# Encoder norm sums: three of the seven pair additions of one half move from VectorE to accumulating DMAs

### What does this kernel compute?

```python
def _ln(x, g, b):
    m = x.mean(-1, keepdims=True)
    v = ((x - m) ** 2).mean(-1, keepdims=True)
    return (x - m) / jnp.sqrt(v + 1e-05) * g + b

def enc(W1, b1, g, be, W2, b2):
    h = jax.nn.gelu(_ln(x @ W1.T + b1, g, be), approximate=False)
    return (h @ W2.T + b2).reshape(Bsz, N, D)
sr = enc(er_W1, er_b1, er_g1, er_be1, er_W2, er_b2)
si = enc(ei_W1, ei_b1, ei_g1, ei_be1, ei_W2, ei_b2)
# then projections, attention, superposition and the tower, which the change leaves alone
```

### What was edited?

`BY_DMA` holds, for each half, how many pairs are added by DMA. In half 1 the pairs 1, 2 and 3 now are: GpSimd issues for each an accumulating DMA into `acc` and one into `acc2`, each after the one before it into the same tile has landed. VectorE adds the pairs 4 to 7, and waits ahead of pair 4 until all six have landed. ScalarE writes the squares into two buffers in turn, and ahead of the squares 3, 4 and 5 waits for the landing of the squares 1, 2 and 3. There are two such norms, in the first product of g = 1 and of g = 3.

```diff
-        BY_DMA = (0, 0)
+        BY_DMA = (0, 3)
```

### What did one profiled run look like?

The page is one execution under the profiler, slowest core; times in us unless marked ns, Lnnn a source line. Parts: engine busy times, 40 slices in busy tenths (PEclk is TensorE's granted clock), DMA queues, the critical chain, the costliest instruction groups (busy, mean ns, idle before and its releaser), DMA issues. The chain is left out here.

```text
span 3113.5 us, 34372 instructions
## 1 busy us (share of the span) xinstructions
PE 2796.4 (90%) x12152; PEld 2285.7 (73%) x12152; DVE 1951.3 (63%) x2603; ACT 1096.0 (35%) x1567; POOL 656.7 (21%) x648
## 2 busy tenths in 40 slices
PE   7999899999997999799999967999978777767788
PEld 6888688888886888688888856777756656656666
DVE  5477867653787666422222128989838999898254
ACT  3333553234344632222111112333433433333354
POOL 1120113021201130000000000110146666666100
PEclk9999899999999999899999988999989889988899
DMA  8974479887845696443333449999551111122431
GB/s 278 214 221 152 122 189 247 283 234 180 239 158 126 165 254 223 157 188 135 135 151 144 163 142 203 233 226 204 151 183 34 47 40 35 41 98 94 150 108 41
DMA packets 207204, 497.36 MB, mean 160 GB/s; under 512 B 20530, under 2 KB 88114, under 8 KB 193012
## 3 DMA queue, kind: packets, MB, share of 16 engines
q1 hardware_dynamic: 179040, 376.05, 38.8%
q0 software_dynamic: 20848, 71.65, 12.6%
q10 hardware_dynamic: 7204, 48.24, 3.8%
HBM read 372.15 MB, written 98.57 MB: 151 GB/s over the span
## 5 line engine op out<-in xcount | busy, mean ns | idle before, releaser
L51 PE MATMUL enc_acc<-enc_b_hi,enc_w_hi 128*128 128x512 f32 x1792 | 704.3, 393 | 47.7 <-DVE enc_w_lo L574 23.9
L52 PE MATMUL enc_acc<-enc_b_lo,enc_w_hi 128*128 128x512 f32 x1792 | 700.9, 391 | 0.0
L53 PE MATMUL enc_acc<-enc_b_hi,enc_w_lo 128*128 128x512 f32 x1792 | 700.7, 391 | 0.0
L574 DVE TENSOR_TENSOR enc_w_lo<-enc_w_raw,enc_w_hi 128x1024 fp32r<-128x1024 f32 x224 | 299.8, 1339 | 379.2 <-ACT enc_w_hi L454 379.1
L454 ACT ACTIVATE enc_w_hi<-enc_w_raw 128x1024 fp32r<-128x1024 f32 x224 | 236.7, 1058 | 600.4 <-PE enc_acc L53 486.9
L51 PEld LDWEIGHTS enc_acc<-enc_b_hi,enc_w_hi 128*128 128x128 f32 x1792 | 338.9, 189 | 122.1 <-issue 38.6
L52 PEld LDWEIGHTS enc_acc<-enc_b_lo,enc_w_hi 128*128 128x128 f32 x1792 | 339.1, 189 | 71.3 <-issue 1.0
L53 PEld LDWEIGHTS enc_acc<-enc_b_hi,enc_w_lo 128*128 128x128 f32 x1792 | 338.7, 189 | 71.0
L51 PE MATMUL sup_bank<-sup_w_hi,sup_a_hi 128*128 128x512 f32 x512 | 217.3, 424 | 116.6 <-POOL sup_a_lo L1382 95.8
L424 POOL DMA_DIRECT2D enc_w_raw<-in_w_enc x88 | 76.1, 864 | 814.5 <-DMA enc_w_raw<-in_w_enc 807.8
L856 DVE TENSOR_SCALAR proj_stage_d<-proj_acc,proj_b_col 128x512 f32<-128x512 f32 x64 | 43.6, 744 | 289.0 <-PE proj_acc L53 289.0
(11 more groups left out here) (189 smaller groups left out, 5075.0 us busy)
## 6 DMA issues: line engine op xcount, KB each, us to landing
enc_w_raw<-in_w_enc SPq DMA_DIRECT2D x296, 512.0 KB, 4.6
enc_w_raw<-in_w_enc POOLq DMA_DIRECT2D x88, 512.0 KB, 7.4
qkv<-proj_stage_d SPq DMA_DIRECT2D x32, 1024.0 KB, 3.9
attn_kk<-qkv SPq DMA_DIRECT2D x64, 512.0 KB, 17.7
enc_block<-enc_block POOLq DMA_DIRECT2D x48, 512.0 KB, 12.7
qkv<-proj_stage_a ACTq DMA_DIRECT2D x24, 1024.0 KB, 3.9
proj_s_raw<-s SPq DMA_DIRECT2D x18, 1024.0 KB, 7.6
sup_a_raw<-attn SPq DMA_DIRECT2D x68, 256.0 KB, 3.2
```

The lines of the kernel that those rows point to most:

```text
L51: nc.tensor.matmul(out, ah, bh, start=first, stop=False)
L52: nc.tensor.matmul(out, ah, bl, start=False, stop=False)
L53: return nc.tensor.matmul(out, al, bh, start=False, stop=last)
L574: nc.vector.tensor_tensor(w_lo[:, n % WS], in_slot(raw_index(g, p, i)), w_hi[:, n % WS].bitcast(F32), ALU.subtract).then_inc(w_lo_done, 1)
```

### How fast was the old version?

| | |
|---|---|
| median of 3 runs | 3118.96 us (3118.81 to 3120.14) |
| profiled execution, time | 3115.25 us |
| profiled execution, span | 3113.5 us, granted clock 0.955 |
| TensorE busy | 2796.4 us (90%) |
| VectorE busy | 1951.3 us (63%) |
| ScalarE busy | 1096.0 us (35%) |
| GpSimd busy | 656.7 us (21%) |
| software DMA queue (GpSimd's) | 71.65 MB, 12.6% of the DMA engines' span |

### What was expected?

TensorE was taken to wait for VectorE's late bank read; landing at 360 plus 7.5 us let it resume near 367.5, not 369.3: 1.8 us a norm, 3 to 4 in all, giving 3115 us, range 3096 to 3138.

### Faster or slower?

About level: a run takes 0.28% less time than it did.

The changed kernel takes 3110.64 us (median of 10 runs, 3106.41 to 3114.08), the kernel before 3119.11 us (10 runs, 3116.91 to 3120.14): ratio 0.9972, 95% interval 0.9963 to 0.9982, 8.5 us or 0.28% faster. The profiled execution took 3112.06 us, its span is 3110.2 us.

A forecast was written before the change was run, and what follows sets the result against it.

The forecast's parts named there:

- TensorE is held up by VectorE: Second GEMM's first product, again in the fourth: TensorE waits 10.93 us until 369.32 for a bank VectorE reads at 367.89.
- 8 to 14 us a norm would be free: Each norm: without six additions (about 9 us) and two waits for squares, VectorE could be 8 to 14 us earlier.
- two waits of 2.60 us for squares: VectorE's waits for squares in each norm, counted as removed along with the six additions, 2.60 us each.
- The chain's length: Three serial accumulating DMAs per accumulator: from about 324, two at the 12.7 us median, the last near 10.5, landing about 360.
- the price of an addition: VectorE's additions at 1.22 to 2.60 us each; six per norm make about 9 us ahead of pair 4.
- The way to end slower: Links queue at 16 us: landed at 373, TensorE waiting to 380, 11 us more a norm, 3141; slower by over 0.2%: 0.28.
- The best case: All DMA links at 8.5 us, chain done at 350: gain some 9 us a norm, 3100 us.

### Why was the prediction right in its direction, and what the gain really is?

The prediction was 3115 us, 4 us faster; measured were 3110.6 us, 8.5 us faster.

**The main cause.** The change replaces VectorE's six additions per norm by a chain of DMAs that costs about as much, and its gain is that VectorE's collisions with GpSimd now fall largely into the wait for that chain. (A collision: a VectorE instruction of two SBUF operands stands still until a GpSimd subtraction beside it is done.) With GpSimd's subtractions cut to 4 columns the kernel took 3107.6 us with the additions on VectorE and 3107.5 us with them on DMAs: no difference that the runs show. With the subtractions whole it took 3118.6 and 3110.6 us. So the collisions cost the kernel before 11.0 us and the changed one 3.2 us, and that difference of 7.8 us is nearly all of the measured 8.5. In the traces the two stages alone, from TensorE's last short wait ahead of each norm to its resuming, show the same: the collisions cost 10.1 and 3.6 us, a difference of 6.5 out of the 7.7 us by which the change shortens the stages. The other 1.1 us is the chain against the additions, shorter by 1.6 us in one norm and longer by 0.5 in the other. The collisions did not become shorter: in the first norm VectorE's instructions beside subtractions, ahead of the bank read that TensorE waits for, ran 4.8 us over their 1.22 us in the kernel before (3.31, 2.60 and 2.54 us) and 6.6 us in the changed one (6.64 and 2.40 us). In the kernel before all of it stood in line with the work that TensorE waited for. In the changed one the 5.4 us of the first of them stand where VectorE would have waited 6.36 us for a DMA without them.

**That TensorE is held up by VectorE, which comes late to a bank read because it works in program order: right.** In the first norm TensorE's wait for the bank ended at 369.3 us before and at 365.2 after, and with the pairs added by nobody and the subtractions narrow at 357.8, with 5.9 us of waiting left.

**That 8 to 14 us a norm would be free with nothing in the place of the additions: too much.** With the pairs added by nobody the kernel came 8.0 us below the kernel before when the subtractions were narrow (4 columns) in both (4.0 us a norm; 5.4 by the stages in the traces), and 11.9 us when they were whole (6 us a norm; 5.8 by the stages). The upper end counted two waits of 2.60 us for squares as free. They did not come free: with the additions gone and the subtractions narrow VectorE waited 2.35 and 3.49 us at the same places for the high parts of weights, which ScalarE makes right behind those squares.

**The chain's length: the mis-sized term.** The three DMAs in series into one accumulator were set at 12.7, 12.7 and 10.5 us from about 324, the last landing at about 360. In the first norm those of the squares were issued from 322.35, took 12.2, 10.0 and 11.0 us and landed at 356.07. From there to TensorE's resuming the prediction had 7.5 us; it was 9.1, mostly since a third subtraction beside VectorE's first addition behind the landing made that addition 2.40 us long. Together TensorE resumed at 365.2 in place of the forecast 367.5. Counted from its last short wait ahead of each norm it gained 3.4 and 4.3 us where the forecast had 1.8 in each; that is 4.1 of the 4.4 us between 3115 and 3110.6.

**What the prediction left out.** It did not look at GpSimd's subtractions at all, although two of the three VectorE additions in the rows that it read, those of 2.60 and 2.54 us, were long for that reason. It took 1.22 to 2.60 us as the price of an addition. That it came near the time rests on comparing the landing with the measured resume of the kernel before, a figure that had the collisions in it. So the direction was right partly by luck: with the subtractions cut to 4 columns the same move brought nothing that the times show (3107.6 and 3107.5 us).

**The way to end slower** was three DMAs of 16 us each. None was near that (9.2 to 12.3 us over both norms), but the chain had little to spare: with a fourth pair by DMA VectorE waited 16.10 us for the landing and the kernel took 3119.8 us, as long as before the change.

**The best case** was a landing at 350 and a gain of some 9 us a norm, 3100 us. The prediction's own terms give more: 350 and 7.5 us behind it are 357.5, 11.8 us ahead of 369.3, which is about 3095 us. No run came near it with the additions made: the fastest, with subtractions of 4 columns, took 3107.5 us.

What stays open: the 3.2 us and 3.9 us that the changed kernel gained when the subtractions alone or the chain alone were taken away are small against the intervals of those runs, and lean on the traces (3.6 and 4.0 us over the two stages), which are one execution each. Why a single later execution kept only 3.3 of the 8.0 us at the encoders' end was not pursued.

### What carries over to other kernels?

Work moved off a busy engine is worth only what the path beside it is shorter: six VectorE additions of about 1.2 us and two waits were matched by three DMA links of 10 to 12 us in series. Before pricing a move, look for instructions of one shape with two durations (1.22 and 2.5 us): here the excess belonged to a neighbour, and moving it from the line of work into a wait was worth more than the move itself (6.5 of 7.7 us over the two stages). And where two delays end within a microsecond of each other, as here, taking away one shows little (3.2 and 3.9 us) and taking away both shows 11.1.

### What did the runs show of the hardware?

A 128x1024 subtraction on GpSimd held a VectorE addition, subtraction or multiplication of two SBUF operands until it was done (the held instruction ended 1.08 to 1.09 us after it in the collisions of the first norm, before and after the change), and two in a row held it through both: 6.64 us for a 1.22 us instruction. The profile books the held time as VectorE's busy time, so it shows as no wait of any kind. The stamps don't show who came first: that VectorE instruction starts at 346.02 in the trace, 0.15 us ahead of the GpSimd instruction that held it.

Accumulating DMAs of 512 KB inside SBUF took 9.2 to 12.3 us from issue to landing in the changed kernel, and 7.2 us for the last of four, when the DMA engines were less busy (share 0.69 in 357 to 365 us, 1.07 in 350 to 357). Four in a row instead of three moved the end by 8.1 us (VectorE's first addition behind them 364.70 in place of 356.65).
